# Key masks of a fused projection stage: from a store and a load through memory to TensorE and a copy

## The chip, the cores and the metric

The kernel runs on one core of one Trainium2 chip. The metric is the device time of one execution in microseconds (us). A core has TensorE (PE in the profile, with its weight loads as PEld), VectorE (DVE), ScalarE (ACT), GpSimd (POOL) and SyncE (SP), which work side by side and meet only at semaphores, and 16 DMA engines that serve the transfers issued by SP's queue (SPq).

## The reference, cut to what matters

Two attention layers with 16 heads of 32 features, then a small MLP, then an attention against the context, for 4 batches of 1024 rows of 512 features, all in float32. The part that the change touches is the passage from the first attention to the second:

```python
x1 = _layernorm(x + z, ln1_g, ln1_b)
mask1 = 1.0 - jnp.all(x1 == 0, axis=2, keepdims=True).astype(x1.dtype)
z = _mha(x1, context, Wq2, Wk2, Wv2, mask1, causal=False)

def _mha(x, kv, Wq, Wk, Wv, mask, causal):
    m = mask[:, None]
    Q = jnp.einsum('bsd,hdk->bhsk', x, Wq) * m
    K = jnp.einsum('bsd,hdk->bhsk', kv, Wk) * m
    V = jnp.einsum('bsd,hdk->bhsk', kv, Wv) * m
    energy = jnp.einsum('bhsk,bhtk->bhst', Q, K)
    lengths = jnp.sum(energy[:, :, 0, :] != 0, axis=-1)
```

`mask1` is one number, 0 or 1, for each row of `x1`. It is applied to the keys and values, so to the rows of the context.

## The kernel before, in words

The program runs six stages one after the other: projections of the first attention (`project`), the first attention (`attend`, names `self_*`), the **fused stage** `norm_project` (names `proj_*` in its part of the trace, about 888 to 1313 us), the second attention (`cross_*`), the MLP and the last attention. Between stages all engines meet.

The fused stage does, for each batch b of 4 and each tile c of 8 (128 rows), the residual and layer norm that give `x1`, and it does the projections to Q, K and V of the second attention. Its main loop has 12 steps j in each batch. In steps 0 to 3 TensorE makes the Q features of batch b (`feature_block`, two blocks of 12 matmuls of 128x512 in a step, line L1082), in steps 4 to 7 the K features (the same line) with the energies of the first query (`energies0`, L1106, six matmuls), in steps 8 to 11 the values (`value_block`, L1094, two blocks). Beside this, the same steps prepare batch b+1: TensorE turns z into rows (`turn_z`, L1051, four 128x128 transposes into the PSUM bank `z_rows`) in steps 1 to 8 and x1 into columns (`turn_x1`, L1059, into the bank `turned`) in steps 4 to 11. VectorE takes `z_rows` (L1311), adds the residual, and takes the moments; GpSimd finishes the scale (L1232, L1236) and applies gain and shift (L1241, L1243); ScalarE normalizes (L1152). Batch 0 has this preparation ahead of the loop, tile by tile.

Each engine works off its own list in order. An engine that waits holds back all that is listed behind. On SP's list stand all loads and stores of the stage: tiles of x and z (`load_tile`), x1 (`store_tile`, L935), the split Q and K features (`store_stage`, L960, four groups each; a staging buffer `st` is used by every second group, so ScalarE's first copy L1183 into it waits for the store of two groups earlier), the context in two halves of 512 columns (`load_source`, L952, into `raw`).

The key masks take this way: ScalarE sums the absolute values of an x1 tile (L1160), VectorE makes 128 numbers 0 or 1 of them, one on each partition (`mask1`, L1305, into `keep1`). `store_mask` (L940) writes those 128 numbers of 4 bytes to `key_mask` in memory, one tile at a time (32 stores). `load_keep` (L945) waits for the four stores of a half and loads 512 numbers back, the same row to each of 128 partitions, into `keep[h]` (8 loads of 256 KB). GpSimd multiplies the context half with it (`mask_source`, L1249, four multiplications of 128x512). VectorE splits the result into a high and a low part (`split_source`, L1288, L1290), and K features and values are made of these. `load_keep` stands on SP's list in the middle of the others: for batch b+1 the first half in step 8, the second in step 11; for batch 0 the first half after tile 4, the second after the loads of tiles (1, 0) and (1, 1).

Of the kernel before, what the change touches and what calls it, by code (L numbers as in the profile page):

```python
# [27 lines left out]
ACT = mybir.ActivationFunctionType  # L28
AX = mybir.AxisListType

P = 128
B, S, D, H = 4, 1024, 512, 16
DK = D // H
NC = S // P
ND = D // P
HALF = 512
NS = S // HALF
# [12 lines left out]
def wait(eng, sem, value):  # L50

    if isinstance(value, int) and value <= 0:
        return
    eng.wait_ge(sem, value)
# [792 lines left out]
def norm_project(nc, stage, ident, x_rows, z_t, den, g_row, b_row, keep0, keep1, x1_rows, key_mask, kv_src,  # L847
# [4 lines left out]
    with ExitStack() as ctx:  # L852
        s = Space(nc, ctx, stage)
        R, RZ = 8, 4
        STEPS = 12
# [33 lines left out]
        consts_in, norm_in, den_in, ready = s.sem("consts_in"), s.sem("norm_in"), s.sem("den_in"), s.sem("ready")  # L889
        w_in, w_split_hi, w_split = s.sem("w_in"), s.sem("w_split_hi"), s.sem("w_split")  # L890
        raw_in = [s.sem(f"raw_in{h}") for h in range(NS)]
        keep_in = [s.sem(f"keep_in{h}") for h in range(NS)]
        masked = [s.sem(f"masked{h}") for h in range(NS)]
        split_hi, split = s.sem("split_hi"), s.sem("split")
        pj_done, hi_done, lo_done = s.sem("pj_done"), s.sem("hi_done"), s.sem("lo_done")
# [13 lines left out]
        xn_done, gained, x1_done = s.sem("xn_done"), s.sem("gained"), s.sem("x1_done")  # L909
        x1_turned, x1t_hi, x1t_lo = s.sem("x1_turned"), s.sem("x1t_hi"), s.sem("x1t_lo")  # L910
        x1_out = [s.sem(f"x1_out{i}") for i in range(R)]
        mask_out = [s.sem(f"mask_out{h}") for h in range(NS)]

        block = s.block()

# [1 line left out]
        def _(sp):  # L917
# [14 lines left out]
            def store_tile(b, c):  # L932
                n = NC * b + c
                sp.wait_ge(x1_done, n + 1)
                sp.dma_start(x1_rows[b, c * P:(c + 1) * P, :], x[n % R][:, :]).then_inc(x1_out[n % R], 16)  # L935

            def store_mask(b, c):
                n = NC * b + c
                sp.wait_ge(keep1_done, n + 1)
                sp.dma_start(key_mask[b, c * P:(c + 1) * P].unsqueeze(1), keep1[:, n, :]).then_inc(mask_out[c // 4], 16)  # L940

            def load_keep(b, h):
                sp.wait_ge(mask_out[h], 64 * (b + 1))
                wait(sp, masked[h], ND * b)
                sp.dma_start(keep[h][:, :], key_mask[b, h * HALF:(h + 1) * HALF].partition_broadcast(P)).then_inc(keep_in[h], 16)  # L945

            def load_source(b, h):
                if b:
# [21 lines left out]
            def step(b, j):  # L970
                if j == 0 and b:
                    store_values(b - 1)
                if 1 <= j <= 2 * NG:
                    store_stage(b, (j - 1) // NG, (j - 1) % NG)
                if j == 10:
                    store_lengths(b)
                if b + 1 == B:
                    return
                if 3 <= j < NC + 3:
                    store_tile(b + 1, j - 3)  # L980
                if 4 <= j:
                    store_mask(b + 1, j - 4)
                if j + 2 < NC:
                    load_tile(b + 1, j + 2)
                if j >= 10 and b + 2 < B:
                    load_tile(b + 2, j - 10)
                if j == 6:
                    for h in range(NS):
                        load_source(b + 1, h)
                if j == 8:  # L990
                    load_keep(b + 1, 0)
                if j == 11:
                    load_keep(b + 1, 1)

            sp.dma_start(den_sb, den).then_inc(den_in, 16)
            for c in range(2):
# [8 lines left out]
            load_w(1)  # L1005
            for c in range(NC):
                store_tile(0, c)
                if c:
                    store_mask(0, c - 1)
                if c + R < NC:  # L1010
                    load_tile(0, c + R)
                if c == 3:
                    load_source(0, 0)
                if c == 5:
                    load_source(0, 1)
                if c == 6:
                    load_w(2)
                if c == 4:
                    load_keep(0, 0)
            store_mask(0, NC - 1)  # L1020
            load_tile(1, 0)
            load_tile(1, 1)
            load_keep(0, 1)
            for b in range(B):
                for j in range(STEPS):
                    step(b, j)
            store_values(B - 1)
            for i in range(R):
                sp.wait_ge(x1_out[i], 16 * len(range(i, B * NC, R)))
            for h in range(NS):  # L1030
                sp.wait_ge(mask_out[h], 64 * B)
            for i in range(2):
                sp.wait_ge(staged_out[i], 32 * NG * B)
            sp.wait_ge(v_out, 16 * B)
# [3 lines left out]
        def _(pe):  # L1038
# [7 lines left out]
            def turn_z(b, c):  # L1046
                n = NC * b + c
                pe.wait_ge(z_in[n % RZ], 16 * (n // RZ + 1))
                wait(pe, zn_done, n)
                for d in range(ND):  # L1050
                    last = pe.transpose(z_rows[:, d * P:(d + 1) * P], z[n % RZ][:, d, :], ident[:, :])  # L1051
                last.then_inc(z_turned, 1)

            def turn_x1(b, c):
                n = NC * b + c
                pe.wait_ge(x1_done, n + 1)
                wait(pe, x1t_lo, n)
                for d in range(ND):
                    last = pe.transpose(turned[:, d * P:(d + 1) * P], x[n % R][:, d * P:(d + 1) * P], ident[:, :])  # L1059
                last.then_inc(x1_turned, 1)  # L1060
# [10 lines left out]
            def feature_block(b, which, g, h):  # L1071
                if b == 0:
                    pe.wait_ge(w_split, which + 1)
                if which:
                    pe.wait_ge(split, 2 * b + h + 1)
                else:
                    pe.wait_ge(x1t_lo, NC * b + 4 * h + 4)
                k = 8 * which + 2 * g + h
                bank_free(b, k)
                for n, (wt, xt) in enumerate(TERMS):  # L1080
                    for d in range(ND):
                        last = pe.matmul(pj[k % 4][:, :], (w_hi, w_lo)[wt][which][:, d, g * P:(g + 1) * P],  # L1082
                                         src[which][xt][:, d, h * HALF:(h + 1) * HALF],
                                         start=(n == 0 and d == 0), stop=(n == 2 and d == ND - 1))
                last.then_inc(pj_done, 1)
# [24 lines left out]
            def step(b, j):  # L1110
                if b + 1 < B and 1 <= j <= NC:
                    turn_z(b + 1, j - 1)
                if b + 1 < B and j >= 4:
                    turn_x1(b + 1, j - 4)
                if j < 2 * NG:
                    for h in range(NS):
                        if b == 0 and j == 0 and h:
                            for c in range(4, NC):
                                turn_x1(0, c)
                        feature_block(b, j // NG, j % NG, h)  # L1120
                    if j > NG:
                        energies0(b, j - NG - 1)
                else:
                    value_block(b, 2 * (j - 2 * NG))
                    if j == 2 * NG:
                        energies0(b, NG - 1)
                    value_block(b, 2 * (j - 2 * NG) + 1)

            pe.wait_ge(ready, 2)
            turn_den()  # L1130
            pe.wait_ge(rden_done, 1)
            for c in range(NC):
                turn_z(0, c)
                if c >= 4:
                    turn_x1(0, c - 4)
            for b in range(B):
                for j in range(STEPS):
                    step(b, j)

        @block.scalar  # L1140
        def _(act):
# [20 lines left out]
            def turned_hi(b, c):  # L1162
                n = NC * b + c
                act.wait_ge(x1_turned, n + 1)
                if b and c == 0:
                    act.wait_ge(pj_done, BLOCKS * (b - 1) + 8)
                act.activation(src[0][0][:, :, c * P:(c + 1) * P], turned[:, :].rearrange("p (t s) -> p t s", t=ND), ACT.Copy)\
                   .then_inc(x1t_hi, 1)

            def first_half(b, which, g, h):  # L1170
                k = 8 * which + 2 * g + h
# [20 lines left out]
            def step(b, j):  # L1192
                if b + 1 < B:
                    if j >= 4:
                        turned_hi(b + 1, j - 4)
                    if 2 <= j < NC + 2:
                        normalize(b + 1, j - 2)
                    if 3 <= j < NC + 3:
                        abs_x1(b + 1, j - 3)
                for x in range(2):  # L1200
                    if j < 2 * NG:
                        if b == 0 and j == 0 and x:
                            for c in range(4, NC):
                                turned_hi(0, c)
                        first_half(b, j // NG, j % NG, x)
                    else:
                        value(b, 2 * (j - 2 * NG) + x)
                if b + 1 < B and j < NC:
                    abs_x(b + 1, j)

            abs_x(0, 0)
            abs_x(0, 1)
            for c in range(NC):
# [5 lines left out]
                if c:  # L1219
                    abs_x1(0, c - 1)  # L1220
            abs_x1(0, NC - 1)
            for b in range(B):
                for j in range(STEPS):
                    step(b, j)

        @block.gpsimd
        def _(pool):
# [15 lines left out]
                pool.tensor_tensor(x[n % R][:, :], x[n % R][:, :], b_sb[:, :], ALU.add).then_inc(x1_done, 1)  # L1243

            def mask_source(b, h):
                pool.wait_ge(keep_in[h], 16 * (b + 1))
                pool.wait_ge(raw_in[h], 16 * (b + 1))
                for d in range(ND):
                    pool.tensor_tensor(raw[h][:, d, :], raw[h][:, d, :], keep[h][:, :], ALU.mult).then_inc(masked[h], 1)  # L1249
# [956 lines left out]
```

## Time and profile before

| | us |
|---|---|
| three runs, median | 2959.97 |
| three runs, lowest and highest | 2959.60, 2968.78 |
| the profiled execution | 2957.25 |
| its span from first to last instruction | 2955.5 |
| mean granted TensorE clock in it | 0.953 of full speed |

The profiled execution lies 2.7 us under the median of the three runs. Its first attention ends and the fused stage begins near 888 us; the second attention's first matmul comes at 1319 us. In the rows below, a timeline row gives the start in us, the duration in us, engine, line, operation, what is written and read, and in brackets how long the engine had been idle before it and what it waited for. A granted clock of 0.50 is 1.2 GHz and one of 1.00 is 2.4 GHz.

### The profile page before, as it was taken

What the parts mean: (1) busy time and instruction counts of PE and PEld (TensorE: products, weight loads), DVE (VectorE), ACT (ScalarE), POOL (GpSimd) and SP (SyncE); (2) the same over time, 40 slices, a digit from 0 to 9 for tenths busy, and PEclk for the clock granted to TensorE, in tenths of its full rate; (3) what the DMA queues carried; (4) which work ended last, traced back from release to release, by engine and by line L of the source; (5) the groups of instructions that cost most, each with busy time, mean ns of one, the idle gap of its engine ahead of it and who ended that gap; (6) DMA issues with size and microseconds to landing.
All of it is one profiled execution on the core that took longest, in us unless ns stands there. A gap on an engine that the chain in (4) does not pass through costs nothing. (4 is left out here: it accounts for less than half of the span.)

```text
span 2955.5 us, 53453 instructions
## 1 busy us (share of the span) xinstructions
PE 2709.4 (92%) x20464; PEld 1977.8 (67%) x20464; DVE 1804.7 (61%) x3070; ACT 1306.7 (44%) x2497; POOL 1582.4 (54%) x1452
## 2 busy tenths in 40 slices
PE   7999799999983898979999999999995998799999
PEld 6888577777762677755666556665553766678777
DVE  5433577777755756427777777777746887453453
ACT  1222266666653334316666666666651443122222
POOL 0000388888875444307888888888884776000000
PEclk9999799999995899989999999999996999899999
DMA  6553344444438899832223232232214231412211
GB/s 246 217 211 143 116 131 127 125 130 131 130 85 173 197 215 233 207 111 80 77 75 87 74 84 77 76 85 74 85 39 134 93 111 47 157 36 100 100 36 36
DMA packets 215086, 346.71 MB, mean 117 GB/s; under 512 B 37777, under 2 KB 122385, under 8 KB 214834
## 3 DMA queue, kind: packets, MB, share of 16 engines
q1 hardware_dynamic: 214834, 343.30, 40.0%
q8 instruction: 164, 2.69, 0.4%
q14 instruction: 88, 0.72, 0.1%
HBM read 215.22 MB, written 126.89 MB: 116 GB/s over the span
## 5 line engine op out<-in xcount | busy, mean ns | idle before, releaser
L788 DVE TENSOR_REDUCE cross_shift<-cross_mx 128x1 f32<-128x1024 f32 x512 | 590.3, 1210 | 128.2 <-PE cross_mx L578 128.2
L718 ACT ACTIVATE cross_weights<-cross_et 128x512 f32<-128x512 f32 x1024 | 536.8, 600 | 213.0 <-PE cross_et L604 206.3
L757 POOL TENSOR_TENSOR cross_chain<-cross_chain,cross_weights 128x1024 f32<-128x1024 f32 x192 | 454.6, 2408 | 0.0
L784 DVE CUSTOM_DVE_ANT_0 self_mx<-self_mx,self_tri 128x128 f32<-128x128 f32 (+7 forms) x512 | 372.2, 781 | 61.7 <-PE self_mx L578 56.1
L757 POOL TENSOR_TENSOR cross_chain<-cross_weights 128x1024 f32<-128x1024 f32 x128 | 311.9, 2437 | 136.8 <-ACT cross_weights L718 136.7
L578 PE MATMUL cross_mx<-cross_k_stack,cross_q_stack 97*128 97x512 f32 x1024 | 365.3, 439 | 21.3 <-DMA cross_k_stack<-len_mask 19.4
L718 ACT ACTIVATE self_weights<-self_et 128x512 f32<-128x512 f32 x576 | 296.1, 605 | 174.6 <-PE self_et L604 174.3
L604 PE MATMUL cross_et<-cross_q_stack,cross_k_stack 99*128 99x512 f32 x1024 | 332.0, 404 | 0.9 <-ACT cross_weights L718 0.6
L747 POOL TENSOR_TENSOR self_pair<-self_weights 128x896 f32<-128x896 f32 (+3 forms) x256 | 329.0, 1306 | 0.0
L578 PEld LDWEIGHTS cross_mx<-cross_k_stack,cross_q_stack 97*128 97x128 f32 x1024 | 166.4, 192 | 130.2 <-DVE cross_shift L788 66.8
L621 PE MATMUL cross_acc<-cross_weights,cross_v 128*32 128x256 f32 x4096 | 248.9, 384 | 0.0
L604 PEld LDWEIGHTS cross_et<-cross_q_stack,cross_k_stack 99*128 99x128 f32 x1024 | 193.1, 189 | 78.2 <-ACT cross_weights L718 34.1
L578 PE MATMUL self_mx<-self_k_stack,self_q_stack 97*128 97x512 f32 (+3 forms) x768 | 219.7, 368 | 20.7 <-DMA self_k_stack<-len_mask 17.5
L604 PE MATMUL self_et<-self_q_stack,self_k_stack 99*128 99x512 f32 (+3 forms) x768 | 210.8, 367 | 1.9 <-DMA self_q_stack<-self_row_lo 1.4
L621 PEld LDWEIGHTS cross_acc<-cross_weights,cross_v 128*32 128x32 f32 x4096 | 120.5, 110 | 113.0 <-issue 24.8
L740 POOL TENSOR_SCALAR_AFFINE_SELECT self_weights<-self_weights 128x128 f32<-128x128 f32 x512 | 138.6, 295 | 101.8 <-ACT self_weights L718 101.8
L760 POOL MEMSET self_k_stack<- 32x1024 f32 x4 | 3.6, 947 | 315.0 <-POOLq L95 315.0
L578 PEld LDWEIGHTS self_mx<-self_k_stack,self_q_stack 97*128 97x128 f32 x768 | 132.3, 194 | 54.8 <-DVE self_shift L784 21.3
L621 PE MATMUL self_acc<-self_weights,self_v 128*32 128x128 f32 (+1 forms) x3328 | 152.7, 320 | 0.0
L604 PEld LDWEIGHTS self_et<-self_q_stack,self_k_stack 99*128 99x128 f32 x768 | 132.4, 192 | 24.1 <-DMA self_q_stack<-self_row_lo 1.7
L621 PEld LDWEIGHTS self_acc<-self_weights,self_v 128*32 128x32 f32 x3328 | 106.4, 110 | 50.3 <-issue 24.0
L1732 ACT ACTIVATE mlp_y<-mlp_y,mlp_rs 128x512 f32<-128x512 f32 x64 | 46.2, 723 | 130.6 <-POOL mlp_rs L1669 66.9
(241 smaller groups left out, 4837.2 us busy)
## 6 DMA issues: line engine op xcount, KB each, us to landing
self_k_stack<-k_split SPq DMA_DIRECT2D x192, 128.0 KB
self_q_stack<-q_split SPq DMA_DIRECT2D x192, 128.0 KB
cross_k_stack<-k_split SPq DMA_DIRECT2D x192, 128.0 KB
cross_q_stack<-q_split SPq DMA_DIRECT2D x192, 128.0 KB
proj_raw<-in_xt SPq DMA_DIRECT2D x16, 1024.0 KB, 8.4
v_heads<-proj_v_batch SPq DMA_DIRECT2D x8, 2048.0 KB, 8.7
q_split<-proj_stage0hi SPq DMA_DIRECT2D x16, 512.0 KB, 3.7
q_split<-proj_stage0lo SPq DMA_DIRECT2D x16, 512.0 KB, 4.6
```

What stands on the lines that cost most here:

```text
L578: last = pe.matmul(scores(n, j, a, z), qst[n % RING][0:K_MAX, j * P:(j + 1) * P], kst[n % RING][0:K_MAX, a:z], start=True, stop=True)
L604: last = pe.matmul(scored(n, k)[:, at:at + z - a], kst[n % RING][0:K_EXP, i * P:(i + 1) * P], qst[n % RING][0:K_EXP, a:z], start=True, sto ...
L621: last = pe.matmul(dst, lhs, blocks[:, ::j[1] - j[0], :], start=start, stop=False, tile_position=(0, r * DK), skip_group_check=True)
L718: act.activation(pt[n % 2][buffer][:, at:at + width], scored(n, k)[:, 0:width], ACT.Exp, scale=SCALE)\
L740: pool.affine_select(out=part, in_=part, pattern=[[1, P]], compare_op=ALU.is_ge, fill=0.0, base=0, channel_multiplier=-1).then_inc(cut_don ...
L747: pool.tensor_tensor(pair[n % 2][p][:, a:], weights(n, 2 * p, a, S), weights(n, 2 * p + 1, a, S), ALU.add).then_inc(sum_done, 1)
L757: pool.tensor_tensor(chain[n % 2][c][:, :], so_far[:, :], pt[n % 2][i][:, :], ALU.add).then_inc(sum_done, 1)
L760: pool.memset(f32(kst[i][3 * DK:P, :]), 1.0).then_inc(k_ones, 1)
L784: dve.tensor_tensor_reduce(out=scores(n, j, 0, end), in0=scores(n, j, 0, end), in1=tri_sb[:, S - end:S], scale=-1.0, scalar=3e38, op0=ALU.add,
L788: dve.tensor_reduce(out, scores(n, j, 0, S), AX.X, ALU.max, negate=True).then_inc(mx_read, 1)
L1732: act.activation(y[k][t][:, :], y[k][t][:, :], ACT.Copy, scale=rs[k][t][:, 1:2])\
```

## The change

The masks no longer go through memory. A new TensorE step `turn_keep(b, h)` takes the four mask columns of a half, each read as 128 equal columns, and transposes them into the PSUM bank `z_rows`, so that every partition holds the row of 512 masks. A new ScalarE step `copy_keep(b, h)` copies the bank into `keep[h]`. GpSimd waits for this copy where it waited for the load. `store_mask` and `load_keep` are gone from SP's list, with the waits that stood in them. The first z tile of each batch now also waits until the bank has been copied.

```diff
-            def store_mask(b, c):
-                n = NC * b + c
-                sp.wait_ge(keep1_done, n + 1)
-                sp.dma_start(key_mask[b, c * P:(c + 1) * P].unsqueeze(1), keep1[:, n, :]).then_inc(mask_out[c // 4], 16)
-
-            def load_keep(b, h):
-                sp.wait_ge(mask_out[h], 64 * (b + 1))
-                wait(sp, masked[h], ND * b)
-                sp.dma_start(keep[h][:, :], key_mask[b, h * HALF:(h + 1) * HALF].partition_broadcast(P)).then_inc(keep_in[h], 16)
...
             def step(b, j):
...
-                if 4 <= j:
-                    store_mask(b + 1, j - 4)
...
-                if j == 8:
-                    load_keep(b + 1, 0)
-                if j == 11:
-                    load_keep(b + 1, 1)
...
+                if c == 0:
+                    wait(pe, keep_copied, NS * b)
...
+            def turn_keep(b, h):
+
+                pe.wait_ge(zn_done, NC * (b + 1))
+                pe.wait_ge(keep1_done, NC * b + 4 * (h + 1))
+                wait(pe, keep_copied, NS * b + h)
+                for d in range(4):
+                    last = pe.transpose(z_rows[:, d * P:(d + 1) * P],
+                                        keep1[:, NC * b + 4 * h + d, :].broadcast_to([P, P]), ident[:, :])
+                last.then_inc(keep_turned, 1)
...
+                if b + 1 < B and j == 9:
+                    turn_keep(b + 1, 0)
...
+                if b + 1 < B and j == STEPS - 1:
+                    turn_keep(b + 1, 1)
...
+            def copy_keep(b, h):
+                act.wait_ge(keep_turned, NS * b + h + 1)
+                wait(act, masked[h], ND * b)
+                act.activation(keep[h][:, :], z_rows[:, :], ACT.Copy).then_inc(keep_copied, 1)
...
             def mask_source(b, h):
-                pool.wait_ge(keep_in[h], 16 * (b + 1))
+                pool.wait_ge(keep_copied, NS * b + h + 1)
```

On SP's list this is the place behind the third x1 tile of batch 0, before the loop, one piece of the difference (a leading minus is before, a plus the change; the moved line numbers of the context and weight loads make them appear on both sides).

```order
 L935 DMA x1_rows<-proj2_x3 128x512
-L940 DMA key_mask<-all_keep1 128x1
-L952 DMA proj2_raw0<-in_ctxt 128x4x512
+L942 DMA proj2_raw0<-in_ctxt 128x4x512
 L935 DMA x1_rows<-proj2_x4 128x512
-L940 DMA key_mask<-all_keep1 128x1
-L945 DMA proj2_keep0<-key_mask 128x512
 L935 DMA x1_rows<-proj2_x5 128x512
-L940 DMA key_mask<-all_keep1 128x1
-L952 DMA proj2_raw1<-in_ctxt 128x4x512
+L942 DMA proj2_raw1<-in_ctxt 128x4x512
 L935 DMA x1_rows<-proj2_x6 128x512
```

Between the store of x1 tile 4 and that of tile 5 nothing stands now, where a load stood that waits for four stores.

On TensorE this is the change's list at the entry to the loop: `turned` is x1 turned, `all_keep1` are the masks.

```order
L1038 MATMUL proj2_z_rows<-all_ident,all_keep1 128x128 x4
L1070 MATMUL proj2_pj0<-proj2_src0hi,proj2_w_hi0 128x512 x4
L1070 MATMUL proj2_pj0<-proj2_src0hi,proj2_w_lo0 128x512 x4
L1070 MATMUL proj2_pj0<-proj2_src0lo,proj2_w_hi0 128x512 x4
L1047 MATMUL proj2_turned<-all_ident,proj2_x4 128x128 x4
...
L1047 MATMUL proj2_turned<-all_ident,proj2_x7 128x128 x4
L1038 MATMUL proj2_z_rows<-all_ident,all_keep1 128x128 x4
L1070 MATMUL proj2_pj1<-proj2_src0hi,proj2_w_hi0 128x512 x4
```

The two rows of L1038 are new; the first stands ahead of the first feature block, the second between the last turned x1 tile and the second feature block. The other six stand in steps 9 and 11 of the batches 0 to 2.

## Rows read from the trace of the kernel before

**Rows 1.** The page, part 1: busy us, share of the span, instructions.

```profile
PE 2709.4 (92%) x20464; PEld 1977.8 (67%) x20464; DVE 1804.7 (61%) x3070; ACT 1306.7 (44%) x2497; POOL 1582.4 (54%) x1452
```

**Rows 2.** Who waited for whom, TensorE, 885 to 1320 us: total, times, longest.

```profile
PE proj_z_rows L1051 <- DVE proj_z L1311: 19.3, 8, 6.0
PE proj_z_rows L1051 <- DMA proj_z<-z_t: 16.8, 3, 10.9
...
PE proj_e L1106 <- DVE proj_stage1lo L1338: 9.2, 2, 6.2
```

**Rows 3.** Timeline of SP's queue, around 940 us.

```profile
940.55 0.32 SPq L945 DMA_DIRECT2D proj_keep<-key_mask  x1
...
946.68 0.50 SPq L929 DMA_DIRECT2D proj_z<-z_t  x1
```

**Rows 4.** Windows: length, busy us of the engines, clock, DMA share, GB/s.

```profile
935.00:940.00 5.00, 5.00 (x14) 3.81 (x13) 0.15 (x1) 1.42 (x3) 4.84 (x4) 0.50 0.07 22
```

**Rows 5.** DMA, 1065 to 1085 us: packets, MB, share of the 16 engines.

```profile
q1 hardware_dynamic: 5659, 7.52, 103.8%
```

**Rows 6.** DMA, 1085 to 1125 us: the same, then issues, KB, median us to landing.

```profile
q1 hardware_dynamic: 4772, 8.71, 94.7%
...
k_split<-proj_stage0lo SPq DMA_DIRECT2D x2, 512.0 KB, 18.9
```

**Rows 7.** DMA issues of the whole run: count, KB, median us to landing.

```profile
x_rows<-proj_x SPq DMA_DIRECT2D x32, 256.0 KB, 13.2
...
x_rows<-mlp_x SPq DMA_DIRECT2D x32, 256.0 KB, 2.0
```

**Rows 8.** DMA issues, 20 to 330 us, the first projection stage.

```profile
k_split<-proj_stage0lo SPq DMA_DIRECT2D x8, 512.0 KB, 3.6
```

**Rows 9.** Timeline of VectorE, 955 to 983 us.

```profile
955.95 0.69 DVE L1338 TENSOR_TENSOR proj_stage0lo<-proj_pj,proj_stage0hi 128x512 fp32r<-128x512 f32 x1 [5.54 <-ACT proj_stage0hi L1183]
966.34 0.15 DVE L1300 TENSOR_SCALAR all_keep<-proj_abs_sum 128x1 f32<-128x1 f32 x1 [9.70 <-ACT proj_abs L1147]
...
974.24 1.33 DVE L1346 TENSOR_SCALAR proj_q0lo<-proj_sel,proj_stage1lo 128x16 fp32r<-128x16 f32 x1
...
982.99 0.23 DVE L1346 TENSOR_SCALAR proj_q0lo<-proj_sel,proj_stage0lo 128x16 fp32r<-128x16 f32 x1
```

**Rows 10.** Timeline of ScalarE, at 941 and at 1108 us.

```profile
941.17 0.59 ACT L1167 ACTIVATE proj_src0hi<-proj_turned 128x512 fp32r<-128x512 f32 x1
...
1108.48 1.09 ACT L1183 ACTIVATE proj_stage0hi<-proj_pj 128x512 fp32r<-128x512 f32 x2 [10.10 <-DMA k_split<-proj_stage0lo]
```

**Rows 11.** Timeline of TensorE, batches 0 and 1.

```profile
1008.75 0.39 PE L1106 MATMUL proj_e<-proj_stage0hi,proj_q0hi 128*32 128x512 f32 x1
...
1010.14 0.60 PE L1051 MATMUL proj_z_rows<-all_ident,proj_z 128*128 128x128 f32 x4
1010.58 0.60 PE L1059 MATMUL proj_turned<-all_ident,proj_x 128*128 128x128 f32 x4
...
1051.05 1.07 PE L1082 MATMUL proj_pj<-proj_src0hi,proj_w_hi 128*128 128x512 f32 x4
...
1053.77 1.07 PE L1082 MATMUL proj_pj<-proj_src0hi,proj_w_hi 128*128 128x512 f32 x4
...
1059.89 0.96 PE L1051 MATMUL proj_z_rows<-all_ident,proj_z 128*128 128x128 f32 x4 [3.23 <-DMA proj_z<-z_t]
```

**Rows 12.** Timeline of TensorE behind two waits, batches 1 and 2.

```profile
1122.13 0.63 PE L1106 MATMUL proj_e<-proj_stage1hi,proj_q0hi 128*32 128x512 f32 x1 [6.19 <-DVE proj_stage1lo L1338]
...
1124.70 1.21 PE L1094 MATMUL proj_pj<-proj_w_hi,proj_src1hi 128*128 128x512 f32 x4
...
1206.83 1.87 PE L1094 MATMUL proj_pj<-proj_w_hi,proj_src1hi 128*128 128x512 f32 x4
...
1211.17 0.60 PE L1059 MATMUL proj_turned<-all_ident,proj_x 128*128 128x128 f32 x4
```

**Rows 13.** Who waited for whom, SP's queue, 885 to 1320 us.

```profile
SPq L945 <- DMA key_mask<-all_keep: 83.0, 8, 12.4
```

More of the change, by code:

```diff
@@ L891, in norm_project @@
         raw_in = [s.sem(f"raw_in{h}") for h in range(NS)]
-        keep_in = [s.sem(f"keep_in{h}") for h in range(NS)]
+        keep_turned = s.sem("keep_turned")
+        keep_copied = s.sem("keep_copied")
         masked = [s.sem(f"masked{h}") for h in range(NS)]
@@ L911, in norm_project @@
         x1_out = [s.sem(f"x1_out{i}") for i in range(R)]
-        mask_out = [s.sem(f"mask_out{h}") for h in range(NS)]
         block = s.block()
@@ L1007, in _ @@
                 store_tile(0, c)
-                if c:
-                    store_mask(0, c - 1)
                 if c + R < NC:
@@ L1017, in _ @@
                     load_w(2)
-                if c == 4:
-                    load_keep(0, 0)
-            store_mask(0, NC - 1)
             load_tile(1, 0)
             load_tile(1, 1)
-            load_keep(0, 1)
             for b in range(B):
@@ L1029, in _ @@
                 sp.wait_ge(x1_out[i], 16 * len(range(i, B * NC, R)))
-            for h in range(NS):
-                sp.wait_ge(mask_out[h], 64 * B)
             for i in range(2):
@@ L1119, in step @@
                                 turn_x1(0, c)
+                            turn_keep(0, 1)
                         feature_block(b, j // NG, j % NG, h)
@@ L1135, in _ @@
                     turn_x1(0, c - 4)
+            turn_keep(0, 0)
             for b in range(B):
@@ L1204, in step @@
                                 turned_hi(0, c)
+                            copy_keep(0, 1)
                         first_half(b, j // NG, j % NG, x)
@@ L1209, in step @@
                     abs_x(b + 1, j)
+                if b + 1 < B and j == 9:
+                    copy_keep(b + 1, 0)
+                if b + 1 < B and j == STEPS - 1:
+                    copy_keep(b + 1, 1)
             abs_x(0, 0)
@@ L1221, in _ @@
             abs_x1(0, NC - 1)
+            copy_keep(0, 0)
             for b in range(B):
```

## The prediction

> **What bounds the kernel now.** I read the page first: TensorE is busy for 92% of the span [rows 1], so time can be won only where TensorE stands idle or runs at its lower clock. The change touches the fused stage alone, so the second view is who waited for whom on TensorE between 885 and 1320 us [rows 2]. Two kinds of wait there have to do with transfers. The turning of z waits 16.8 us in three pieces for z tiles from memory, 10.9 of them in one; and the energies wait 9.2 us in two pieces (6.2 and so 3.0) for VectorE's line L1338. A third kind, 19.3 us for L1311, is mostly TensorE being fed by VectorE and GpSimd, in part before the loop starts.
>
> The third view is SP's queue. It waits 83.0 us in eight pieces, up to 12.4 us at a time, for its own mask stores to land [rows 13]. The first piece, ahead of the loop, ends with the mask load at 940.55 [rows 3], although the 16 DMA engines are nearly idle from 935 to 940: share 0.07, 22 GB/s [rows 4]. Behind that wait stand the second context half, the third weight matrix and the first z tile of batch 1, issued at 946.68 [rows 3]. This tile is the one that TensorE awaits for 10.9 us.
>
> The fourth view is DMA throughput, to see whether mask stores slow others. From 1065 to 1085 us, before the first mask store of that batch, the queue moves 7.52 MB at a share of 103.8% [rows 5]. From 1085 to 1125 us, with mask stores, it moves 8.71 MB in twice the time at a share of 94.7% [rows 6]. At the first rate, 332 engine-us for 7.52 MB is 44 engine-us for a MB; the second stretch used 606 where 384 would do. The 222 that remain are spread over five mask stores issued in it: some 44 engine-us each, or 2.8 us of all sixteen engines for 512 bytes. Two controls speak for the masks as cause: the same 256 KB store of a tile to a row tensor takes 13.2 us beside them and 2.0 us in the MLP [rows 7], and the same 512 KB store of K features takes 18.9 us here [rows 6] and 3.6 us in the first projection stage, which has no masks [rows 8]. Through the staging buffers this reaches TensorE: ScalarE waits 10.10 us for such a store before L1183 [rows 10], VectorE's L1338 follows, and the energies wait for that (6.19 us) [rows 12].
>
> The Trainium skill, page "DMA: Bandwidth & Descriptors", section "Specifications", says that transfers need at least 512 bytes for line rate and that smaller ones become a read-modify-write; a store of 128 pieces of 4 bytes is the extreme of this. By that rule the removal of the stores is the larger half of the gain, and the trace agrees with it: 218 against 376 GB/s in the two stretches (8.71 MB in 40 us, 7.52 MB in 20 us).
>
> **The change part by part.**
>
> *SP's queue and the first z tile (term A).* Without the wait SP issues the second context half, the weights and the z tile of batch 1 some 6 us earlier and into engines that are idle. The z tile then lands before TensorE asks for it at 955 us. But TensorE alone doesn't set the pace there: VectorE stood idle for 9.70 us until 966.34 for the same reason (the x tile, through ScalarE) and then works without a gap, and TensorE waits for it twice before 1000 us. So the gain is VectorE's: 9.7 us [rows 9]. One collision goes too: GpSimd's mask multiplication now runs while VectorE is idle, and a small VectorE operation that took 1.33 beside it takes 0.23 alone [rows 9]; I count 1.1. One ScalarE copy stands in the chain of turned x1 tiles before the second feature block, at the price of L1167, 0.59 us [rows 10]. A = 9.7 + 1.1 - 0.6 = 10.2.
>
> *The next batch's z tile (term B).* In steps 8 and 11 SP waits again, which delays the z tiles of batch 2; TensorE waits 3.23 us for one [rows 11], and the block behind an idle stretch runs at the lower clock. A block at the high clock takes 1053.77 - 1051.05 = 2.72 us [rows 11]; one behind such a wait took 1211.17 - 1206.83 = 4.34 us [rows 12], 1.6 more. B = 3.2 + 1.6 = 4.8.
>
> *K features and staging buffers (terms C and D).* Without mask stores I expect the K stores to land in some 4 us; the wait in ScalarE goes and with it the waits of the energies. C, in batch 1: 6.2, and its six energies took 1124.70 - 1122.13 = 2.57 [rows 12] where six at the high clock take 1010.14 - 1008.75 = 1.39 [rows 11], 1.2 more; C = 7.4. D, in batch 2: 3.0 + 1.6 = 4.6.
>
> *What is added on TensorE.* Eight turns of four transposes. The trace has no transpose of masks; the nearest rows are four transposes of z, 0.44 us from start to start [rows 11]. The two of batch 0 lie before the loop in gaps that TensorE has anyway, between turned x1 tiles; they would cost 1.1 us each at the low clock if that cover were gone. The other six stand in full stretches: 6 x 0.44 = 2.6 us. Less than nothing is excluded, as no work goes from TensorE; more would need a wait. Their waits: `zn_done` and `keep1_done` of tiles that VectorE finished a step earlier, and `keep_copied`, which ScalarE sets in the same step for the first half. Behind a waiting turn the value blocks would be held, and ScalarE's value copies with them.
>
> *What is added on ScalarE and for GpSimd.* Eight copies of 0.59 us, seven of them in idle time of ScalarE, which is the least busy engine [rows 1]. GpSimd's multiplications start earlier, as the mask is there at once; they were later than VectorE wanted. The 2 MB of mask loads also leave the DMA engines.
>
> *Sum.* 10.2 + 4.8 + 7.4 + 4.6 - 2.6 = 24.4 us. Against the profiled execution: 2957.25 - 24.4 = 2932.9. The median of the runs is 2.7 higher, so 2959.97 - 24.4 = 2935.6 us is the forecast for the median.
>
> **The rivals.**
>
> *More.* VectorE and GpSimd may run with fewer collisions, and waits for L1311 in the loop may go: 3.2 and 3.3 us in batch 0 and 1.9 in batch 1 are in the 19.3 [rows 2], and one block at the low clock (1.6). If the six turns were hidden as well, 24.4 + 8.4 + 1.6 + 2.6 = 37.0, so 2923. Against it: VectorE has no gap in that stretch to give away.
>
> *The slow stretch is not the masks.* The context halves (2 MB) and x1 stores share the stretch of 1085 to 1125 us, and K stores may land late because of them. Then only A and B are won: 10.2 + 4.8 - 2.6 = 12.4, so 2947.6. For it: the first projection stage has no x1 stores. Against it: the x1 store at 2.0 us in the MLP [rows 7]. The Trainium skill, same page, section "Latency and other measured facts", has the trip to memory and back as the main part of a fixed cost of some 2 us for a DMA and says that lighter load makes it smaller. By that rule alone a mask store would cost its own latency and hold nobody, which is this rival's time. The trace speaks against it with the halved throughput.
>
> *Little is won.* VectorE becomes the bound at once: z arrives earlier, but GpSimd's multiplications now fall on VectorE's splits and stretch them as in the row of 1.33 against 0.23 [rows 9], and K stores stay slow. Then B alone stands against the turns: 4.8 - 2.6 = 2.2, so 2957.8.
>
> *Slower.* The turns hold TensorE's queue. `turn_keep(b+1, 0)` in step 9 waits for z of tile 7 and for ScalarE's copies; the second in step 11 stands just ahead of the next batch's features. With the other terms won, each of the six turns would have to hold TensorE for (24.4 + 2.6) / 6 = 4.5 us to cancel the gain and about 6 us to pass 0.3%; if the gain of C and D also fails, (12.4 + 2.6 + 8.9) / 6 = 4.0 us do. That gives 2969 or more. For it: a longer wait also drops the clock, 1.6 us each time. Against it: VectorE takes tile 7 in step 8, a whole step before the turn, and K stores that land early make VectorE earlier still.
>
> **How the numbers follow.** The forecast's case has a chance of 0.66, the rival of more 0.08, that of the slow stretch by other causes 0.13, that of little 0.09, slower 0.04. A measurement of this kernel can tell about 0.3%, 8.9 us, from no change. The first three are faster by more than that: 0.87. The fourth is within it: 0.09. The last is 0.04. The predicted time is that of the first case, 2935.6. The range goes from the rival of more (2923) less 2 us to the rival at 2947.6 plus 2.4 us, 2921 to 2950: these hold 0.87 by the cases, and some of each lies outside.
>
> **What would show it.** Right would be: no wait of SP on masks; the first z tile of batch 1 issued before 942 us on this clock of the span, and no wait of TensorE for it; tile and K stores landing in 2 to 6 us; over 300 GB/s in the K steps of batches 1 and 2; no wait of the energies; `turn_keep` at 0.3 to 0.5 us from start to start in steps 9 and 11 with no idle before it. Wrong would be: K stores still at 10 us or more (then terms C and D fail), L1311 waits that grow by what z saves (term A fails), or idle time of TensorE before L1038 (the slower rival).

## The result, and the profile after

| | before | changed |
|---|---|---|
| median of four runs, us | 2959.78 | 2931.48 |
| lowest and highest | 2957.94, 2968.78 | 2929.89, 2934.80 |
| profiled execution | 2957.25 | 2934.80 |
| its span | 2955.5 | 2933.1 |
| granted clock | 0.953 | 0.956 |

The medians differ by 28.3 us; the ratio is 0.990, with a 95% interval of 0.9878 to 0.9922. The forecast was 24.4 us less, the range 2921 to 2950. The profiled execution of the changed kernel is the slowest of its four.

The waits of TensorE in the changed kernel, from 885 to 1300 us (total in us, times, longest):

```profile
PE proj_z_rows L1029 <- DVE proj_z L1316: 18.1, 7, 6.0
...
PE proj_z_rows L1029 <- DMA proj_z<-z_t: 3.3, 1, 3.3
```

Against [rows 2] the wait for z from memory fell from 16.8 to 3.3 us, and the one that is left lies ahead of the loop. The waits of the energies (9.2 us) are gone from the list altogether. The wait for VectorE's L1311 (now L1316) is still there: 19.3 and 18.1 us.

The changed kernel's queue of SP around 940 us:

```profile
931.24 4.02 SPq L935 DMA_DIRECT2D x_rows<-proj_x  x2
935.29 0.44 SPq L942 DMA_DIRECT2D proj_raw<-in_ctxt  x1
...
943.74 0.48 SPq L929 DMA_DIRECT2D proj_z<-z_t  x1
```

In this execution the whole stage lies 2.3 us later (TensorE's first matmul in it at 894.80 against 892.54), so the z tile that came at 946.68 [rows 3] and now comes at 943.74 is issued 5.2 us earlier in the stage (2.94 + 2.26).

The changed kernel's DMA from 880 to 1290 us, issues with KB and median us to landing:

```profile
q1 hardware_dynamic: 50368, 80.01, 56.2%
...
x_rows<-proj_x SPq DMA_DIRECT2D x32, 256.0 KB, 3.6
...
k_split<-proj_stage0lo SPq DMA_DIRECT2D x8, 512.0 KB, 4.3
```

The x1 stores land in 3.6 us instead of 13.2 [rows 7], the K stores in 4.3, where they took 18.9 in the worst stretch [rows 6].

The changed kernel's TensorE at five places; a row with L1070 here is the first of a batch's first feature block:

```profile
937.33 2.04 PE L1070 MATMUL proj_pj<-proj_src0hi,proj_w_hi 128*128 128x512 f32 x4 [2.07 <-DVE proj_src0lo L1336]
...
948.67 1.09 PE L1047 MATMUL proj_turned<-all_ident,proj_x 128*128 128x128 f32 x4 [5.71 <-DVE proj_src0lo L1336]
...
994.32 1.09 PE L1029 MATMUL proj_z_rows<-all_ident,proj_z 128*128 128x128 f32 x4 [3.31 <-DVE proj_z L1316]
...
1046.20 0.60 PE L1038 MATMUL proj_z_rows<-all_ident,all_keep 128*128 128x128 f32 x4
1046.55 1.17 PE L1070 MATMUL proj_pj<-proj_src0hi,proj_w_hi 128*128 128x512 f32 x4
```

A batch lasts from one such first block to the next (for batch 0 of the changed kernel 1046.55 - 937.33 = 109.2). The changed kernel was measured again in two of the three later series of runs (the recorded texts say call for a series). The same readings in all profiles give this table:

| TensorE's time, us | batch 0 | batch 1 | batch 2 |
|---|---|---|---|
| before | 116.6 | 94.3 | 83.6 |
| changed, profiled execution of the result | 109.2 | 79.1 | 79.1 |
| changed, again in the second later series | 106.4 | 79.1 | 79.1 |
| changed, again in the third later series | 105.5 | 79.1 | 79.1 |

Batches 1 and 2 now have no idle piece above 0.5 us; they are all work. The turns stand in them at full speed: the turn at 1046.20 is followed by the feature block 0.35 us later. Batch 0 still has its waits. In the first profile TensorE waited 3.31 us ahead of 994.32, and the next block ran at a granted clock of 0.56 and took 4.79 us (995.91 to 1000.70) in place of 2.72. A windows row (length, busy us of the engines, clock, DMA share, GB/s):

```profile
995.91:1000.70 4.79, 4.79 (x14) 3.79 (x13) 4.69 (x9) 2.13 (x4) 3.42 (x5) 0.56 0.53 212
```

In the two others that wait was 1.70 us and the granted clock behind it 1.00. The shorter wait (1.6) and the block (2.1) make 3.7 us; the two batches are shorter by 2.8 and 3.7, as the other waits of batch 0 differ by some tenths too.

### The profile page after: what moved, and what is told of

Read it like the earlier page. It is cut to its first block and busy times, and to the rows that moved or that the text cites. A ratio compares the mean times of both kernels' runs of the same rounds, so it can differ in the third digit from the quotient of the medians.

```text
span 2933.1 us, 53490 instructions
## 1 busy us (share of the span) xinstructions
PE 2709.8 (92%) x20496; PEld 1980.4 (68%) x20496; DVE 1807.4 (62%) x3070; ACT 1311.7 (45%) x2505; POOL 1580.9 (54%) x1452
## 5 line engine op out<-in xcount | busy, mean ns | idle before, releaser
L621 PEld LDWEIGHTS self_acc<-self_weights,self_v 128*32 128x32 f32 x3328 | 106.1, 110 | 50.3 <-issue 24.3
```

Source lines behind the costliest of these rows:

```text
L621: last = pe.matmul(dst, lhs, blocks[:, ::j[1] - j[0], :], start=start, stop=False, tile_position=(0, r * DK), skip_group_check=True)
```

## The experiments

Each result is a ratio to the kernel before in the same series, with its 95% interval. The kernel before had medians of 2965.7, 2959.8 and 2965.0 us in the three series. The first has the experiments with mask stores alone, stores and waits, loads alone, and the first run of the moved copy; the second those with pieces of 512 bytes, pieces 512 bytes apart and the later multiplication; the third the others.

**Mask stores alone.** In the changed kernel the stores are back, and nobody waits for them.

```diff
+            def store_mask(b, c):
+                n = NC * b + c
+                sp.wait_ge(keep1_done, n + 1)
+                sp.dma_start(key_mask[b, c * P:(c + 1) * P].unsqueeze(1), keep1[:, n, :]).then_inc(mask_out[c // 4], 16)
...
+                if 4 <= j:
+                    store_mask(b + 1, j - 4)
```

> The changed kernel with the 32 mask stores of 128 pieces of 4 bytes put back at their old places in SP's queue; nobody waits for them and nothing is loaded. Theory (the pieces hold the DMA engines): K stores land in 10 us or more again, the energies wait for VectorE's L1343 again, terms C and D (7.4 + 4.6 us) come back: about 2943 us, and the DMA share in the K steps is near 0.95 at under 250 GB/s. Rival (only SP's waits cost): K stores land in some 4 us, 2931 us.

Measured: 2948.6 us, ratio 0.9944 (0.9927 to 0.9962), where the changed kernel, which did not stand in this series, has 0.9882 to 0.990 in the others. The batches take 115.2, 88.5 and 85.5 us. DMA of this kernel, 880 to 1290 us:

```profile
q1 hardware_dynamic: 52808, 77.86, 78.7%
...
k_split<-proj_stage0lo SPq DMA_DIRECT2D x8, 512.0 KB, 18.3
...
key_mask<-all_keep SPq DMA_DIRECT2D x32, 0.5 KB, 13.3
```

and its TensorE in batch 1:

```profile
1112.01 0.64 PE L1107 MATMUL proj_e<-proj_stage1hi,proj_q0hi 128*32 128x512 f32 x1 [6.74 <-DVE proj_stage1lo L1356]
```

Stores of 16 KB in all bring back the slow K stores and the energies' wait, with SP free and no load. The rival that only SP's waits cost falls, and so does the one that the context loads and x1 stores make the stretch slow: they are in the changed kernel too. By the ratios to the changed kernel this is 0.4 to 0.6% (13 to 18 us). Within this series the only neighbour with the turns and without stores is the kernel with the moved copy (below), at 2924.3 us: 24.3 us less, of which some 2 us may be the copy's place.

I had expected 2943 us, from the terms C and D alone. The stores cost more than that, and in batch 0 too: it takes 115.2 us against 105.5 to 109.2, and TensorE waits there 3.37 us for a z tile and 3.62 us for the energies, though SP waits for no store.

**Stores and SP's waits.** As above, and SP waits for them where the mask load stood.

```diff
+            def await_masks(b, h):
+                sp.wait_ge(mask_out[h], 64 * (b + 1))
...
+                if j == 8:
+                    await_masks(b + 1, 0)
+                if j == 11:
+                    await_masks(b + 1, 1)
```

> As the run before, and SP also waits for the stores of a half to land at the four kinds of places where the mask load stood; still no load, masks by TensorE. Theory: terms A and B come on top of C and D, so 2957 to 2960 us as the kernel before, less nothing for the missing loads. Rival (only SP's waits cost): also near 2960, but then the run with stores alone is at 2931. If the 2 MB of loads cost something themselves, this stays 2 us or more under the kernel before.

Measured: 2963.5 us, ratio 0.9998 (0.9984 to 1.0011), batches 119.8, 94.5 and 88.5. The whole gain is gone, so stores and waits together are the cost of the kernel before; the waits are 0.0054 of it, 16 us (15.0 by the medians). Against the 13 to 18 us of the stores by the ratios the two can't be ranked; against the 22 to 24 us within the series the stores are the larger part. A cost of the loads is smaller than what this comparison can tell, which also has the turns and the copies on the side without loads.

**Loads alone.** The kernel before without stores and their waits; the mask load reads the gain vector, so the masks do not reach the keys.

```diff
-                sp.wait_ge(mask_out[h], 64 * (b + 1))
                 wait(sp, masked[h], ND * b)
-                sp.dma_start(keep[h][:, :], key_mask[b, h * HALF:(h + 1) * HALF].partition_broadcast(P)).then_inc(keep_in[h], 16)
+                sp.dma_start(keep[h][:, :], g_row.partition_broadcast(P)).then_inc(keep_in[h], 16)
```

> The kernel before without its mask stores and without the wait for them; the eight mask loads stay at their places and read the gain vector instead of the masks, so keys are scaled by gains and the output differs. Theory: the loads cost nothing that TensorE sees, K stores land in 3 to 5 us; it lacks the eight turns and the copies, so 2926 to 2932 us, at or a little under the changed kernel. Rival (the loads or their places cost too): 2936 us or more.

Measured: 2922.7 us, a little under what I expected, ratio 0.9855 (0.9833 to 0.9876), batches 104.2, 78.2 and 78.2. The loads cost TensorE nothing in batches 1 and 2, which have no idle piece. Against 79.1 the batches show what two turns cost: 0.9 us, so 0.44 each, as put down. With 2 MB more to move the DMA stays fast (K stores 4.3 us).

**The size of the pieces.** The same count of pieces, each 512 bytes (rows of the identity matrix, 64 KB a store).

```diff
+                sp.dma_start(key_mask[n * P:(n + 1) * P, :], ident[:, :]).then_inc(mask_out[c // 4], 16)
```

> The changed kernel with 32 stores at the old places of the mask stores, but each of 128 pieces of 512 bytes (the identity matrix, 64 KB, to a scratch tensor); nobody waits for them. Theory (what hurts is that a piece is only 4 bytes): K stores land in 3 to 6 us, the time is within 3 us of the changed kernel. Rival (what hurts is the number of pieces and stores, whatever their size): K stores land in 10 us or more and the time is 12 us or more above the changed kernel, as with 4 bytes.

Measured: 2925.2 us, ratio 0.9882 (0.9867 to 0.9898), in a series in which the changed kernel has 0.9884 (0.9868 to 0.9901). The stores' row in its DMA view, 880 to 1290 us:

```profile
key_mask<-all_ident SPq DMA_DIRECT2D x32, 64.0 KB, 3.1
```

The number of pieces costs nothing that can be measured. This alone would have pointed to their size.

**The place of the pieces.** 4 bytes each again, but 512 bytes apart in memory.

```diff
+                sp.dma_start(key_mask[n * P:(n + 1) * P, 0, :], keep1[:, n, :], allow_slow_non_contiguous=True).then_inc(mask_out[c // 4], 16)
```

> The changed kernel with the 32 stores of 128 pieces of 4 bytes, each piece now 512 bytes from the next in memory instead of side by side; nobody waits for them. Theory (pieces that fall into one small block of memory wait for each other there): K stores land in 3 to 6 us, within 3 us of the changed kernel. Rival (any 4-byte piece is slow wherever it goes): K stores land in 10 us or more, 12 us or more above the changed kernel, as with the pieces side by side.

Measured: 2926.4 us, ratio 0.9888 (0.9869 to 0.9907). DMA of this kernel, 880 to 1290 us:

```profile
q1 hardware_dynamic: 55740, 81.80, 59.1%
...
k_split<-proj_stage0lo SPq DMA_DIRECT2D x8, 512.0 KB, 4.7
...
key_mask<-all_keep SPq DMA_DIRECT2D x32, 0.5 KB, 3.1
```

The same 32 stores of 128 pieces of 4 bytes land in 3.1 us instead of 13.3 and hold nobody. They are cut up alike: the view counts 7974 packets under 512 bytes here, 7732 with the pieces side by side and 3176 in the changed kernel. So the size of 4 bytes alone is not the cause. Lying side by side alone is not either, as the 512-byte pieces of the last experiment follow each other in memory without gaps too. It takes both: small pieces that lie close together.

**How far apart.** The same with 64 bytes from piece to piece (`key_mask` of shape `[B * S, 16, 1]`).

> The changed kernel with 32 stores of 128 pieces of 4 bytes, 64 bytes apart; nobody waits for them. Theory (pieces hurt each other when they fall into one block, and the block is 64 bytes or less): as with 512 bytes apart, within 3 us of the changed kernel, mask stores land in 3 to 4 us. Rival (the block is larger than 64 bytes): K stores land late again, in 5 us or more, and the time is 5 us or more above the changed kernel.

Measured: 2929.9 us, ratio 0.9884 (0.9869 to 0.9899), mask stores landing in 3.1 us. In this series the changed kernel has 2928.1 us and 0.9882 (0.9864 to 0.9899). 64 bytes are enough.

**SP's waits on stores that land fast.** Pieces 512 bytes apart, with the waits of the second experiment.

> The changed kernel with 32 stores of 128 pieces of 4 bytes, 512 bytes apart, and SP waiting for them where the mask load stood; no load. Theory (SP's waits cost 15 us only since the adjacent pieces land so late, in 13 us): the stores land in some 3 us, SP waits little, 0 to 4 us above the changed kernel. Rival (any wait of SP for landing at these places costs terms A and B): 10 us or more above the changed kernel.

Measured: 2929.6 us, ratio 0.9883 (0.9866 to 0.99), batches 106.1, 79.1 and 79.1. The mask stores land in 3.3 us. The waits stand where they stood and cost nothing that can be measured: SP waits for these stores once, 2.0 us, where its mask loads waited 83.0 us in all [rows 13]. So both parts of the gain have one cause: the stores were slow, and SP's waits for them were long for that reason.

**The multiplication in batch 0.** Only GpSimd's first multiplications are held back.

```diff
+            pool.wait_ge(x1t_lo, 5)
             mask_source(0, 0)
```

> The changed kernel with only GpSimd's first mask multiplications of batch 0 held back until the first of the four turned x1 tiles has been split; the copy on ScalarE stays where it is. Theory (most of the lost time is the collision with VectorE): TensorE's wait of 5.71 us falls to about 3.1, which is the 2.5 of before and one copy of 0.6, and batch 0 takes 105 to 107 us instead of 109.2. Rival (the copy's place in ScalarE's list is what costs): the wait stays above 5 us.

Measured: 2926.4 us, ratio 0.9884 (0.9869 to 0.9899), no difference to the changed kernel of the series (2925.6) in the time. Batch 0 takes 103.3 us, under the 105 to 107 that I expected and the 106.4 of the changed kernel in this series. The profile shows what happens. GpSimd's first multiplications in the changed kernel, then VectorE there, and VectorE here, where they start at 941.86:

```profile
944.19 4.93 POOL L1254 TENSOR_TENSOR proj_raw<-proj_raw,proj_keep 128x512 f32<-128x512 f32 x4 [1.32 <-ACT proj_keep L1167]
```

```profile
945.46 1.25 DVE L1351 TENSOR_SCALAR proj_q0hi<-proj_sel,proj_stage0hi 128x16 fp32r<-128x16 f32 x1
946.63 1.30 DVE L1351 TENSOR_SCALAR proj_q0lo<-proj_sel,proj_stage0lo 128x16 fp32r<-128x16 f32 x1
```

```profile
940.81 0.23 DVE L1352 TENSOR_SCALAR proj_q0hi<-proj_sel,proj_stage0hi 128x16 fp32r<-128x16 f32 x1
940.96 0.23 DVE L1352 TENSOR_SCALAR proj_q0lo<-proj_sel,proj_stage0lo 128x16 fp32r<-128x16 f32 x1
```

The two small VectorE operations stand in the chain that leads to the next turned x1 tile; beside the multiplications they take 1.25 and 1.30 us, and 0.23 each without them. From the start of batch 0's first feature block to the first matmul that turns the next x1 tile after the wait TensorE took 8.8 us before (934.46 to 943.24), 11.3 in the changed kernel (937.33 to 948.67) and 9.2 here (932.7 to 941.92). So the collision costs 2.1 us of this chain and the copy the 0.5 that are left. TensorE's wait fell to 4.16 us, not to 3.1: its first block took 4.49 us here at a granted clock of 0.60, against 5.04 at 0.53 in the changed kernel, and left more of the chain as a wait.

**The copy moved.** The first mask copy of batch 0 goes behind the second of four turned tiles on ScalarE.

```diff
-            copy_keep(0, 0)
...
                                 turned_hi(0, c)
+                                if c == 5:
+                                    copy_keep(0, 0)
                             copy_keep(0, 1)
```

> The changed kernel with the first mask copy of batch 0 on ScalarE moved from ahead of the first feature copy to behind the second of the four turned x1 tiles. Theory (the copy itself and the GpSimd multiplications that it releases early stretch VectorE's two small operations and delay the chain of turned tiles): TensorE's wait of 5.71 us goes back to about 2.5, and the time falls by about 3 us, to 2928 to 2929. Rival (the later mask makes the K features of batch 0 wait): no gain, 2931 or more.

> The changed kernel with the first mask copy of batch 0 behind the second of the four turned x1 tiles, with more rounds. Theory (copy 0.5 us and collision 2.1 us in the chain of batch 0 are real): 2.6 us under the changed kernel of the same call, and no more. Rival (the 5 us between the profiles of batch 0 are all its doing): 5 us or more. Rival (the difference is noise of the clock's rise): within 1 us.

Measured: 2924.3 us, ratio 0.9857 (0.983 to 0.9884), and 2926.0, ratio 0.9872 (0.9857 to 0.9887). In the series of the second one the changed kernel stands beside it at 2928.1 and 0.9882 (0.9864 to 0.9899):

> The changed kernel once more, as the measure for the later copy within one call: ratio to the kernel before 0.988 to 0.990.

The chain is back at 8.8 us, though TensorE's wait in it is 3.15 and 3.57 us and not the 2.5 that I expected; batch 0 takes 103.9 and 103.4 us. In the one series that has both kernels the medians are 2.1 us apart and the intervals overlap; that it is faster than the changed kernel is shown by the profiles' batch 0 alone, not by the times. Both series put it clearly under the kernel before.

The changed kernel stood in the second series too, beside the experiments with pieces of 512 bytes, pieces apart and the later multiplication:

> The changed kernel as it is, for the comparison within one call: ratio to the kernel before near 0.990, batches of 109.2, 79.1 and 79.1 us on TensorE.

Measured: 2925.6 us, ratio 0.9884 (0.9868 to 0.9901). Its two later ratios are so both near 0.988, 0.2% below the first, and the intervals overlap.

## Why the prediction held, and where a step missed

*Time and sign.* 24.4 us were forecast, 28.3 measured on the medians, and 34 and 37 us (1.2%) in the later series, so the forecast was on the low side. The mechanism held: SP's waits and slow K stores, with TensorE behind both. How it was shared out did not: the forecast gave batch 0 to SP's waits alone (A) and the stores only C and D, 12.0 us against 15.0 for A and B. Stores that nobody waits for cost 13 to 24 us, depending on the kernel that they are compared with, and lengthen batch 0 as well. The sum also disagrees with the forecast's own sentence that the stores are the larger half.

*Term A, batch 0.* With its two turns (0.9) the forecast was 9.3 us less; the profiles show 7.4, 10.2 and 11.1. The size came out near, in part by luck, as two errors went against each other. One is the collision. I wrote that GpSimd's multiplication "now runs while VectorE is idle". That holds for the second half. The first half's moved onto VectorE's line L1351 in the chain of turned tiles and cost 2.1 us there; the multiplication of the second half left VectorE's busy stretch, as I said. The other error is a cost that the term had at nothing: behind the wait of 10.9 us TensorE's next block took 4.87 us (966.94 to 971.81) instead of 2.72, at a granted clock of 0.56 from 966.17 to 972, and these 2.1 us went with the wait. The kernel before:

```profile
966.94 2.05 PE L1082 MATMUL proj_pj<-proj_src0hi,proj_w_hi 128*128 128x512 f32 x4
...
971.81 1.09 PE L1082 MATMUL proj_pj<-proj_src0hi,proj_w_hi 128*128 128x512 f32 x4
```

*Terms B and C, batch 1.* 4.8 + 7.4 - 0.9 = 11.3 forecast, 15.2 measured. The term was sized too small: I kept a wait of 1.9 us for L1311 in this batch, and an energies' wait of 0.8 us was not counted; both are gone. The 1.2 us that are left are not assigned.

*Term D, batch 2.* 4.6 - 0.9 = 3.7 forecast, 4.5 measured.

*The turns.* 2.6 us forecast for six, 0.44 each measured, no wait ahead of any of them. The slower rival is out.

*The cause of the slow stretch.* That the mask stores hold the DMA engines was right, and the experiments show it. The reason that I drew on was not enough. The Trainium skill, page "DMA: Bandwidth & Descriptors", section "Specifications", asks for 512 bytes for line rate, and I let that rule carry "the extreme of this". Pieces of 4 bytes land as fast as pieces of 512 when they are 64 bytes apart (3.1 us both), so here size alone did not decide. The size of the cost was read well: the share over 880 to 1290 us is 78.7% with the pieces side by side and 59.1% with them apart, which is 0.196 x 410 x 16 / 32 = 40 engine-us a store by my estimate, beside the 44 that I worked out before. But 128 small packets alone don't need it, as they are there in both kernels; it is time that comes on top when the pieces are side by side.

*Two signs that I asked for and that did not come.* The first z tile of batch 1 was to be issued before 942 us and was issued at 943.74; counted from the start of the stage it is 941.5, so it held only after that correction. No wait of TensorE for it is left. The other was over 300 GB/s in the K steps: from 1075 to 1110 us the changed kernel moves 9.47 MB, 271 GB/s, at a share of 74.3%. The engines are idle for a quarter of it, as nobody asks for more. A rate is a mark of speed only where the engines are full; the landing times were the better sign.

## What to carry to other kernels

A store that is too small to matter by its bytes can slow the other transfers in flight: look at its time to landing, and compare landing times of equal transfers with and without it. Do not store single words from many partitions side by side; 64 bytes apart costs nothing that could be measured here, and turning 512 of them on TensorE costs 0.44 us, with a copy of 0.59 us on ScalarE. When a wait goes away, look where the engine that it held back now works, and on whose time.

## What the runs showed of the hardware

128 pieces of 4 bytes from 128 partitions land in 13.3 us (median of 32, from 7.9 to 24.7) when they fill 512 bytes of memory without gaps, and in 3.1 us when they lie 64 or 512 bytes apart (from 1.4 to 8.9). Meanwhile the K stores of 512 KB take 18.3 us beside the first, and 4.3 and 4.7 us beside the others. 128 pieces of 512 bytes without gaps land in 3.1 us. What makes neighbours slow each other was not tried, and neither was any distance between 4 and 64 bytes or any size between 4 and 512.

After the last recorded packet the wait still went on. Before the change the DMA share is 0.07 from 935 to 940 us [rows 4], all of it in the first of these five us:

```profile
936.00:940.00 4.00, 4.00 (x12) 3.03 (x11) 0.15 (x1) 0.72 (x2) 3.84 (x4) 0.50 0.00 0
```

The mask load that waits for the stores comes at 940.55 [rows 3].

A VectorE operation of 128x16 takes 0.23 us alone and 1.25 to 1.30 beside GpSimd's 128x512 multiplication, which takes 1.27 itself. The Trainium skill, page "SBUF — State Buffer", section "SBUF: two separate sides", describes a port pair that VectorE and GpSimd share and that one of them holds for a whole instruction; the trace agrees, as the delay of 1.0 to 1.1 us is that of a little under one multiplication.
